# A recurrent attention stage split into two recurrences of 16 batches, and more unused products at other stages

## The diff under test

In the LSTM the 16 batches of each half get their own state, gates, context sum and output: two recurrences, of which one's products stand between the other's waits. The gates' bank of a half is begun with the gates of x and of h inside the step before; the part of `attn` comes last and ends it. The unused product of the step, the copy of `attn` into `outs` and the selection of each half's last probability go. In the first block the gates' products stand ahead of the last rows' products, and each bank is copied in two pieces. At other stages unused products are added: in the rotary self-attention (13 ahead of the second half's queries, where 6 stood later), at the start and the end of the cross-attentions (5, 6 and 6), in the last router (27 for 14), behind the third mixture's experts (29 for 18), and with the norm behind the first cross-attention. Below, the old step loop's removed lines are mostly left out.

```diff
                 if rope:
                     pe.wait_ge(S["k_rotated"], 2)
                     queries(1)
+                    pe.wait_ge(S["act_values"], 1)
+                    pe.wait_ge(S["dve_values"], 1)
+                    stay_busy(env, 13, SUMS[0])
                     pe.wait_ge(S["q_ready"], 2)
...
-                stay_busy(env, 6 if rope or qk_rope else 2, TURNED[0])
+                stay_busy(env, 6 if qk_rope else 2, TURNED[0])
...
                 keys_values(0)
+                stay_busy(env, 5, 4)
                 scores(0)
                 keys_values(1)
+                stay_busy(env, 6, 4)
                 for k in range(BATCH):
                     for c in range(n_c):
                         turn(k, c)
@@ -1061,6 +1066,7 @@
                     weigh(k)
                     if k + 2 < BATCH:
                         keys_values(k + 2)
+                stay_busy(env, 6, bank_of(0, VALUE))
...
-                    stay_busy(env, 14, 5)
+                    stay_busy(env, 14 if capacity is not None else 27, 5)
...
-                    stay_busy(env, 18, SPARE)
+                    stay_busy(env, 29, SPARE)
...
-    GATES, CTX, OUT = (0, 7), 5, 6
-    TURNED, SCORES = (1, 2), (3, 4)
-    HALF = 4
+    GATES, CTX, SCORES, OUT, TURNED = (0, 7), (5, 1), (3, 4), 6, 2
+    HALF, OWN = 4, BATCH // 2
...
+                pe.wait_ge(S["cleared"], 1)
+                for x in range(2):
+                    for j in range(4):
+                        b = 8 * j + HALF * x
+                        last = nc.tensor.matmul(PS[32 * j:32 * j + HALF, CTX[0], x * D:(x + 1) * D],
+                                                ctxT[:, b:b + HALF, KEYS - 1], w("oc"), start=True, stop=True)
+                last.then_inc(S["last_rows_done"], 1)
...
+                        for j in range(2):
+                            own = slice((2 * half + j) * HALF, (2 * half + j + 1) * HALF)
+                            last = nc.scalar.activation(gx[:, :, :, i, own].rearrange("p t x o -> p x o t"),
+                                                        PS[:, n % 3, j * 2 * P:(j + 1) * 2 * P].rearrange(
+                                                            "p (x o t) -> p x o t", x=2, t=SEQ), ACT.Identity,
+                                                        bias=gb[:, i:i + 1], scale=0.5 if i < 3 else 1.0)
+                        last.then_inc(S["gx_ready"], 1)
...
+                def gates_of(weights, state, x, stop):
+                    for i in range(4):
+                        last = by_columns(GATES[x], slice(i * OWN, (i + 1) * OWN), weights[:, i * P:(i + 1) * P], state,
+                                          False, stop and i == 3)
+                    return last
...
+                def out_of_hidden(t, x):
+                    pe.wait_ge(S["h_ready"], nth(t, x))
+                    by_columns(OUT, slice(x * OWN, (x + 1) * OWN), w_o[:, :], h2[x][:, :], True, False)
+
+                def out(t, x):
+                    pe.wait_ge(S["cx_ready"], nth(t, x))
+                    by_columns(OUT, slice(x * OWN, (x + 1) * OWN), cx[x][:, :],
+                               share[x][:, :, :].rearrange("p j i -> p (j i)"), False, True
+                               ).then_inc(S["out_done"], 1)
+
+                def gates_of_attn(t, x):
+
+                    pe.wait_ge(S["attn_ready"], nth(t - 1, x))
+                    if t < SEQ:
+                        gates_of(w_a, outs_by_half[:, :, x, :, t - 1], x, True).then_inc(S["gates_done"], 1)
...
-                    nc.tensor.matmul(PS[:, TURNED[0], :], ident, zT[:, 0:BANK],
-                                     start=True, stop=True)
...
+                for x in range(2):
+                    gates_of_x(0, x)
+                    gates_of(w_h, h2[x][:, :], x, True).then_inc(S["gates_done"], 1)
+                for t in range(SEQ):
+                    pe.wait_ge(S["h_spread"], nth(t, 0))
                     for i in range(HALF):
                         last = score(0, i)
                     last.then_inc(S["scored"], 1)
+                    pe.wait_ge(S["h_spread"], nth(t, 1))
                     for i in range(HALF - 1):
                         score(1, i)
+                    out_of_hidden(t, 0)
+                    turn_probs(t, 0)
                     score(1, HALF - 1).then_inc(S["scored"], 1)
+                    if t + 1 < SEQ:
+                        gates_of_x(t + 1, 0)
+                        gates_of(w_h, h2[0][:, :], 0, False)
+
+                    for n in range(5):
+                        if n % HALF == 0:
+                            pe.wait_ge(S["pT_ready"], 2 * nth(t, 0) - 1 + n // HALF)
+                        weigh(0, n)
+                    turn_probs(t, 1)
+                    for n in range(5, 2 * HALF):
+                        last = weigh(0, n)
                     last.then_inc(S["summed"], 1)
 
+                    for n in range(2 * HALF):
+                        if n % HALF == 0:
+                            pe.wait_ge(S["pT_ready"], 2 * nth(t, 1) - 1 + n // HALF)
+                        if n == 3:
+                            out(t, 0)
+                        if n == 5:
+                            gates_of_attn(t + 1, 0)
+                        last = weigh(1, n)
+                    last.then_inc(S["summed"], 1)
+                    out_of_hidden(t, 1)
+                    if t + 1 < SEQ:
+                        gates_of_x(t + 1, 1)
+                        gates_of(w_h, h2[1][:, :], 1, False)
+                    out(t, 1)
+                    gates_of_attn(t + 1, 1)
...
+                gates(0, 0)
+                cell(0, 0)
+                gates(0, 1)
+                cell(0, 1)
+                for t in range(SEQ):
+                    exp(t, 0)
+                    exp(t, 1)
+                    out(t, 0)
+                    gates(t + 1, 0)
+                    cell(t + 1, 0)
+                    out(t, 1)
+                    gates(t + 1, 1)
+                    cell(t + 1, 1)
...
+                def hidden(t, x):
+                    if t < SEQ:
+                        nc.vector.scalar_tensor_tensor(gate_spread[x][:, :, :, :].rearrange("p j i m -> p (j i) m"),
+                                                       gt[x][:, 2, :].unsqueeze(2).broadcast_to([P, OWN, HALF]), 1.0,
+                                                       mine[:, :, :, :].rearrange("p j i m -> p (j i) m"),
+                                                       ALU.add, ALU.mult)
+                        dve.drain()
+                        dve.wait_ge(S["tanh_c_ready"], nth(t, x))
+                        nc.vector.tensor_tensor(hbd[x][:, :, :, :], gate_spread[x][:, :, :, :],
+                                                tc[x][:, :].rearrange("p (j i) -> p j i", i=HALF).unsqueeze(3)
+                                                .broadcast_to([P, 4, HALF, HALF]), ALU.mult).then_inc(S["h_spread"], 1)
+                        nc.vector.scalar_tensor_tensor(h2[x][:, :], gt[x][:, 2, :], 1.0, tc[x][:, :], ALU.add, ALU.mult
+                                                       ).then_inc(S["h_ready"], 1)
...
+                def ctx_sum(t, x):
+                    dve.wait_ge(S["summed"], nth(t, x))
+                    nc.vector.scalar_tensor_tensor(cx[x][:, :], lastrow[x][:, :], probs[x][:, KEYS - 1:KEYS],
+                                                   PS[:, CTX[x], 0:D], ALU.mult, ALU.add).then_inc(S["cx_ready"], 1)
...
+                nc.vector.memset(PS[:, CTX[1], :], 0.0)
+                cell(0, 0)
+                hidden(0, 0)
                 for t in range(SEQ):
+                    cell(t, 1)
+                    hidden(t, 1)
+                    top(t, 0)
+                    turned(t, 0)
+                    top(t, 1)
+                    shares(0)
+                    turned(t, 1)
+                    shares(1)
+                    ctx_sum(t, 0)
+                    cell(t + 1, 0)
+                    ctx_sum(t, 1)
+                    hidden(t + 1, 0)
...
-                                lambda t: Norm(env, t, X, zT, pieces=LAST_ALONE), Early())
+                                lambda t: Norm(env, t, X, zT, pieces=LAST_ALONE, busy=4), Early())
```

More of the change, by code:

```diff
@@ L2062, in context_lstm @@
     batch_of_row = env.c("batch_of_row")
-    GATES, CTX, OUT = (0, 7), 5, 6
-    TURNED, SCORES = (1, 2), (3, 4)
-    HALF = 4
+    GATES, CTX, SCORES, OUT, TURNED = (0, 7), (5, 1), (3, 4), 6, 2
+    HALF, OWN = 4, BATCH // 2
     with ExitStack() as s:
         keysT, rows = products.keys, products.rows
-        lastrow = env.sb(s, "projected_ctx_last", [P, D])
-        gx = env.sb(s, "gates_of_x", [P, SEQ + 1, 4, BATCH])
+        lastrow = [env.sb(s, f"projected_ctx_last{x}", [P, D]) for x in range(2)]
+        gx = env.sb(s, "gates_of_x", [P, SEQ, 2, 4, OWN])
         w_a = env.sb(s, "w_attn", [P, 4 * P])
@@ L2074, in context_lstm @@
         outs = env.sb(s, "outs", [P, BATCH, SEQ])
[L2075 to L2083, removed]
```

(95 more changed lines are left out.)

85 lines of the change are left out of this document (7 added, 78 removed).

## What the kernel has to compute

```python
def _L2_xattn_ref(x, context, W_ih, W_hh, b_ih, b_hh, Wq, Wout, b_out):
    def attend(h):
        q = h @ Wq.T
        scores = jnp.einsum('bc,bsc->bs', q, context)
        alpha = jax.nn.softmax(scores, axis=-1)
        ctx = jnp.einsum('bs,bsc->bc', alpha, context)
        return jnp.tanh(jnp.concatenate([ctx, h], axis=-1) @ Wout.T + b_out)

    def step(carry, x_t):
        h, c, attn = carry
        inp = jnp.concatenate([x_t, attn], axis=-1)
        gates = inp @ W_ih.T + b_ih + h @ W_hh.T + b_hh
        i, f, g, o = jnp.split(gates, 4, axis=-1)
        c = jax.nn.sigmoid(f) * c + jax.nn.sigmoid(i) * jnp.tanh(g)
        h = jax.nn.sigmoid(o) * jnp.tanh(c)
        out = attn_out = attend(h)
        return ((h, c, attn_out), out)
    _, outs = jax.lax.scan(step, init, xs)        # 32 steps
...
x = x + _L2_xattn_ref(_layernorm(x, axis=-1), ctx_1024, ...)
```

## Baseline

| | |
|---|---|
| median of three runs | 1304.86 us |
| the profiled execution's own time | 1306.89 us |
| its span in the trace | 1305.1 us |
| TensorE matmul busy | 1126.5 us (86%), mean granted clock 0.944 |
| VectorE / ScalarE / GpSimd busy | 682.3 us (52%) / 465.6 us (36%) / 168.2 us (13%) |
| score products of the LSTM (L2179) | first at 563.6 us, last at 924.7 us |
| tanh of the LSTM's output (L2259) | 32 of them, from 572.6 to 929.9 us |

### One profiled run, no edit

The page is one execution under the profiler, slowest core; times in us unless marked ns, Lnnn a source line. Parts: engine busy times, 40 slices in busy tenths (PEclk is TensorE's granted clock), DMA queues, the critical chain, the costliest instruction groups (busy, mean ns, idle before and its releaser), DMA issues. The chain is left out here.

```text
span 1305.1 us, 40621 instructions
## 1 busy us (share of the span) xinstructions
PE 1126.5 (86%) x17609; PEld 795.5 (61%) x17634; DVE 682.3 (52%) x2090; ACT 465.6 (36%) x1259; POOL 168.2 (13%) x242
## 2 busy tenths in 40 slices
PE   5998887998987799789989999999877789878799
PEld 3776655676655689556555555555555569445466
DVE  3676656888867643433333333333466563356433
ACT  2444364666636334531121121121234313124233
POOL 3112101111100054100000000000001045200000
PEclk8999989999988999899999999999998889887889
DMA  9000000000000035100000000000004013100011
GB/s 377 2 2 1 1 3 1 2 2 3 2 2 2 11 111 168 37 3 3 3 3 3 4 3 3 3 3 4 3 3 108 25 50 93 54 2 2 2 40 40
DMA packets 13840, 38.59 MB, mean 30 GB/s; under 512 B 3345, under 2 KB 7441, under 8 KB 13154
## 3 DMA queue, kind: packets, MB, share of 16 engines
q1 hardware_dynamic: 11618, 33.92, 8.3%
q0 software_dynamic: 2048, 2.12, 0.5%
HBM read 31.27 MB, written 4.76 MB: 28 GB/s over the span
## 5 line engine op out<-in xcount | busy, mean ns | idle before, releaser
L2179 PE MATMUL banks<-scored_ctxT,h_spread 128*8 128x257 f32 x2048 | 123.7, 381 | 14.2 <-DVE h_spread L2302 14.2
L478 POOL TENSOR_TENSOR rstd<-var_eps,constants 128x4 f32<-128x4 f32 (+3 forms) x29 | 30.4, 1049 | 731.6 <-DVE var_eps L447 731.6
L2191 PE MATMUL banks<-projected_ctx,probsT_spread 128*8 128x128 f32 x4096 | 124.3, 273 | 0.0
L1079 ACT ACTIVATE probs<-banks,minus_top 128x257 f32<-128x257 f32 x192 | 88.8, 473 | 85.3 <-DVE minus_top L1113 85.3
L2191 PEld LDWEIGHTS banks<-projected_ctx,probsT_spread 128*8 128x8 f32 x4096 | 102.0, 89 | 19.8 <-DVE probsT_spread L2273 10.7
L2179 PEld LDWEIGHTS banks<-scored_ctxT,h_spread 128*8 128x8 f32 x2048 | 49.6, 89 | 87.8 <-DVE h_spread L2302 40.7
L1023 PE MATMUL banks<-constants,probs 128*86 128x128 f32 x576 | 85.8, 285 | 4.6 <-ACT probs L1079 4.6
L2256 ACT ACTIVATE probs<-banks,minus_top 128x257 f32<-128x257 f32 x64 | 30.5, 477 | 146.8 <-DVE minus_top L2278 146.8
L1113 DVE TENSOR_REDUCE minus_top<-banks 128x2 f32<-128x514 f32 x96 | 63.4, 687 | 29.0 <-PE banks L1014 28.8
L249 PE MATMUL banks<-constants,same_place 128*128 128x512 bf16 x234 | 67.1, 438 | 12.2 <-DMA slot_of<-by_token_L2f_ 3.4
L1023 PEld LDWEIGHTS banks<-constants,probs 128*86 128x86 f32 x576 | 62.8, 126 | 16.1 <-ACT probs L1079 13.6
(11 more groups left out here) (354 smaller groups left out, 2227.3 us busy)
## 6 DMA issues: line engine op xcount, KB each, us to landing
expert<-L1f_experts_dram SPq DMA_DIRECT2D x16, 514.0 KB, 3.8
ctxT<-ctxT_dram SPq DMA_DIRECT2D x1, 4112.0 KB, 15.2
expert<-L2f_experts_dram SPq DMA_DIRECT2D x8, 514.0 KB, 3.5
ctx_rows<-ctx_rows_dram SPq DMA_DIRECT2D x8, 480.0 KB
weights<-weights_dram SPq DMA_DIRECT2D x1, 3809.0 KB, 23.7
expert<-L3f_experts_dram SPq DMA_DIRECT2D x8, 257.0 KB, 2.7
by_token_L1f_<-zeros SPq DMA_DIRECT2D x1, 1024.0 KB, 22.1
by_token_L2f_<-zeros SPq DMA_DIRECT2D x1, 1024.0 KB, 24.0
```

What stands on the lines that cost most here:

```text
L1079: nc.scalar.activation(probs[k % 2][:, c, 0:KEYS], PS[:, bank_of(k, c), 0:KEYS], ACT.Exp, bias=ntop[k % 2][:, c:c + 1], accum_out=total[k ...
L2179: last = nc.tensor.matmul(PS[32 * j:32 * j + 8, SCORES[x], 0:KEYS], hbd[:, j, HALF * x + i, :], keysT[:, 8 * j + HALF * x + i, :], start=i ...
L2191: last = nc.tensor.matmul(PS[32 * j:32 * j + 8, CTX, 0:D], pT[x][:, c, j, i, :], rows[:, 8 * j + HALF * x + i, c, :], start=x + i + c == 0 ...
```

## Timing with the edit

Run time went down by 1.4%.

The kernel after takes 1283.62 us (median of four runs, 1283.47 to 1289.52) against 1305.51 us for the kernel before on the same chip: ratio 0.9857, 95% interval 0.982 to 0.9894, so 1.4% or about 19 us less. The ratio is not the quotient of the two medians, which lie 21.9 us apart. The profiled execution has a span of 1281.7 us, 23.4 us less than that of before.

What follows compares the result with a forecast made beforehand. Each LSTM step was taken as one dependent chain whose waits a second recurrence fills, up to TensorE's work. Sum: 1304.9 - 17 (steps) - 1 (first block) - 7 (unused products) = 1280 us, 8 times in 10 between 1265 and 1294.

Steps and rivals of the forecast that it cites:

- the LSTM's steps: LSTM's 32 steps: two recurrences take each step from 11.48 to 10.9 to 11.0 us, 17 us saved.
- its first block: First block of the LSTM: predicted to gain about 1 us.
- the unused products: Other stages: pay only where the clock rises; half of each cold stretch, smaller gains in cross-attentions, 7 us in all.
- TensorE's need: One LSTM step: scores, weightings, transposes, gate products and outputs take TensorE about 10.3 us by overlapping durations.
- the remaining waits: One LSTM step: 0.6 us added for waits around the second half's context sum, output and tanh.
- The overlap: One LSTM step: TensorE's products counted by overlapping durations, giving a need of about 10.3 us.
- the cold stretches: Rotary attention (clock 0.58) and the stretch before the last experts (0.52): half of each might be won.
- The way to the other side: LSTM: costlier small products or VectorE's fixed order make a step 11.8 us, losing 10 us; 1312 us; slower 0.06.

## Review

### Why the prediction was right, and where its sum was wrong

The time was forecast at 1280 us with a range from 1265 to 1294 us, faster by 1.9%. It is 1283.6 us, 1.4% faster (18.7 us, interval 13.8 to 23.5). Direction and range held, but the sum did not: the forecast was 17 us from the LSTM's steps, 1 us from its first block and 7 us from the unused products. The traces show 3.6 us for the steps and 5.2 us for the first block, and 14.8 us elsewhere. The total came near by luck: the first block and the unused products gave more than was put down for them while the steps gave 13 us less.

**The main cause.** The largest single part of the gain comes from products whose results nobody reads, above all the 44 in the two cross-attentions and the norm behind the first: they fill waits of TensorE, and its clock stays up. In a window of 12 us at the start of the first cross-attention the granted clock was 0.65 before (mostly at 1.2 GHz) and 1.00 after (2.4 GHz throughout), with 56 and 102 matmuls. With these 44 products alone taken out of the new kernel the clock there fell back to 0.68, everything up to the LSTM came 9.7 us later, and the time was 0.9937 (0.9903 to 0.997) of before instead of 0.9857 (0.982 to 0.9894), some 10 us more. With all the new unused products and the old LSTM the kernel won 8.7 us (0.9933 of before, 0.9908 to 0.9959); with the new LSTM and the old unused products it won 5.6 us (0.9957, 0.9933 to 0.9981). These two intervals overlap, and the traces put 8.8 us into the LSTM, 5.2 in its first block and 3.6 in its steps, so whether the products or the whole LSTM gave more is not certain.

**The mis-sized term: the LSTM's steps.** The step was to fall from 11.48 to 10.95 us, 17 us in all; it fell from a mean of 11.53 to 11.37 us (11.41 without the short last step), and the steps together by 3.6 us. With the new LSTM alone the whole kernel took 0.9957 (0.9933 to 0.9981), first block included. TensorE's need had been put at 10.3 us and the remaining waits at 0.6 us. The distances of starts in one step of the kernel after without a pause (11.15 us) show what it holds: scores 3.6 us, weightings 3.8, transposes 0.7, the gate products of `attn` and the hidden state 1.25 (put at 1.8), the products of x 0.7 and the outputs 0.5 (together put at 0.6). That is 10.6 us, and the other 0.6 us is the wait for the second half's tanh of the output. So the remaining waits were sized about rightly, and two other things failed:

- **The overlap.** The terms of the forecast add up to 10.8 us, and it went on with 10.3 us, taking durations to overlap; no row shows these 0.5 us, and the need came to 10.6.
- **The pauses, put at nothing.** A full step takes 11.41 us in the mean and 11.15 at the shortest. Some two thirds of these 0.26 us are TensorE waiting for instructions (5.1 of 7.8 us in 30 steps). In the traces of six kernels with the new LSTM its products paused 45 times for 0.2 us or more with nothing in the profile to wait for, always a multiple of 256 weight loads and products apart, and each pause ended 1.2 to 1.6 us behind the landing of a packet of the instruction queue, though these packets come 4 us apart. In the kernel after the gaps at these places sum to the 5.1 us. With 64 unused instructions a step added (16 small products), put into a wait of 0.5 us where 0.3 us of work should have cost nothing, they sum to 21.5 us, and the steps took 15.6 us more, 0.50 us each. That run took back nearly all that the change won (0.9988 of before). The instruction queue moved 157 packets after and 137 before, 165 with the 64 more, so 8 packets for 2,048 instructions. The Trainium skill, "Runtime: NRT & Kernel Launch", section "Instruction fetch mechanics", says that instructions come in blocks of 256, which the 8 packets and the places of the pauses agree with; it also says that this supply is hidden because instructions are dispatched more slowly than it fills, and here the measurement differs: pauses of 0.2 to 1.3 us in runs of products that start some 10 to 60 ns apart. No run changed the supply itself.

The waits that remain are not free time to be filled by moving work either. With the first half's gate products moved into the first half's wait for its tanh, that wait went, but new ones for the exponentials and the spread probabilities (0.3 us a step each) took its place. The shortest step was 11.10 instead of 11.15 us, and the mean rose to 11.48 us, as the gaps at the ends of instruction blocks came to 9.7 instead of 5.1 us in that one execution; with the loop unchanged they came to 3.8 to 6.6 us in four.

So splitting the recurrence did fill TensorE's idle time, but the small products of the gates and the output doubled in number, and the 16 columns of a half are hardly cheaper than the 32 of both: the 32 instructions of `attn`'s gates take 0.35 us after and took 0.39 us before.

**The first block** was put at 1 us and gave 5.2 us. TensorE stood 5.30 us before its first product there, because the products that needed cleared banks came first and VectorE clears them only behind the scaling of the weights. With that order put back in the new kernel the wait was 4.74 us and the block 3.1 us longer, 17.5 us instead of 14.4. The row of that wait stood in the trace of before and was not used.

**The unused products** were put at 7 us, mostly for the cold stretches in the rotary attention and ahead of the last experts, with less for the cross-attentions. With the old LSTM they gave 8.7 us, and 7 lies within that interval, but the places were the other way round: 9.7 us hung on the cross-attentions' products in the traces. Behind the LSTM 4.3 us were won between the two profiled executions, with the rotary attention's window at 1.00 instead of 0.58 and the one ahead of the last experts at 0.77 instead of 0.52; but there, two kernels with the same code behind the LSTM took 367 us in one execution and 379 us in another, so the gain of the products behind the LSTM is open. The Trainium skill, "TensorE: Matmul & The Clock Gate", section "HAM oscillation — how this bites in real kernels", says that waits between bursts of matmuls bring the clock down and the next burst starts cold. The cross-attention's early window agrees with it: with waits of 1.62 and 1.84 us between its bursts the granted clock was 0.65, and with 0.41 and 0.55 us it was 1.00.

**The way to the other side**, a step of 11.8 us by costlier small products, did not come about, but it was near: the 64 further instructions a step gave 11.87 us. The time of 1312 us put down for it is not the sum of its terms: 1304.9 us and the 10 us lost, less the first block's 1 us, are 1314 us.

### What to carry to other kernels

Before splitting a recurrence in two to fill idle time, count the instructions as well as the columns: small products that get no cheaper with fewer columns double, and on a TensorE that is nearly full the waits that remain and the pauses for the next block of instructions eat what the overlap wins. A pause with no releaser is worth counting from one to the next: here the distance was always a multiple of 256 instructions. Look first for what costs nothing: here an order of products that waited 5 us for cleared banks, and stretches at half clock at the start of a stage; in the two profiled executions the first block and the stages ahead of the LSTM gave 15.7 us, four times as much as the rewritten loop. When several changes come together, put each against its own stage in the trace, since a total can be right by errors that cancel.

### What was not expected of the hardware

In dense runs of small products TensorE paused for up to 1.3 us until its next 256 instructions had landed: all 45 pauses of 0.2 us or more stand a multiple of 256 instructions apart and end 1.2 to 1.6 us behind a packet of the instruction queue. Sixty-four more small instructions a step cost 0.50 us by this, although the wait they stood in was as long. A 128x64 product against the identity between small ones holds TensorE for 0.37 us, and one of the two in a step has 0.44 us of idle weight loading ahead of it (13.1 us in 30 steps).
